# Attention on one core: softplus's logarithm moved to the end of ScalarE's step

## The edit

In ScalarE's list `log1p` goes from the second place, with lag 5, to the last place, with lag 4. It now runs in the step in which its exponential was taken, after the router's exponentials of another sequence, and no longer between the first and the second pair of gelus of the next sequence.

```diff
-            unrolled(SEQS, (4, gelu((0, 1))), (5, log1p), (7, route.copy(act)), (3, copy), (6, primed), (4, gelu((2, 3))),
-                     (4, exp_minus_abs), (7, route.exps(act)))
+            unrolled(SEQS, (4, gelu((0, 1))), (7, route.copy(act)), (3, copy), (6, primed), (4, gelu((2, 3))),
+                     (4, exp_minus_abs), (7, route.exps(act)), (4, log1p))
```

## The computation

```python
q = heads(softplus(gelu(x @ q_w1.T + q_b1) @ q_w2.T + q_b2))
k = heads(softplus(gelu(x @ k_w1.T + k_b1) @ k_w2.T + k_b2))
v = heads(gelu(x @ v_w.T + v_b))
g = heads(gelu(x @ g_w.T + g_b))
z = 1 / (einsum('bhcn,bhc->bhn', q, k.sum(-1)) * SCALE + dim)
out = (einsum('bhnm,bhdm->bhdn', einsum('bhcn,bhcm->bhnm', q, k), v) * SCALE + v) * z
y = (out * g) @ p_w.T + p_b        # added to x; then LayerNorm and top-2 routing for the experts
```

## Where the time went without the edit

| | us |
|---|---|
| median of 3 runs (range) | 1547.44 (1546.04 to 1548.15) |
| the profiled execution | 1547.07 |
| its span in the trace | 1545.3 |
| PE busy | 1278.4 (83%) |
| VectorE (DVE) busy | 1081.3 (70%) |
| GpSimd (POOL) busy | 936.0 (61%) |
| ScalarE (ACT) busy | 778.7 (50%) |
| attention, full steps: busy of 30.00 us, from 950 to 980 | PE 29.44, ACT 29.18, DVE 27.00, POOL 22.73 |

### Its profile

How to read it: one execution, slowest core, us unless ns; L and a number is a source line. 1 busy time by engine, 2 the same in 40 slices (tenths; PEclk the granted TensorE clock), 3 DMA queues, 4 the chain that set the end, 5 groups by cost and what they waited for, 6 DMA issues and landing times. The chain is left out here.

```text
span 1545.3 us, 27281 instructions
## 1 busy us (share of the span) xinstructions
PE 1278.4 (83%) x7480; PEld 1027.0 (66%) x7480; DVE 1081.3 (70%) x3072; ACT 778.7 (50%) x1163; POOL 936.0 (61%) x746
## 2 busy tenths in 40 slices
PE   3565659888719999999997389999639999999994
PEld 1333437666618888888886156666528888888884
DVE  4999958787736666666674359997636666766662
ACT  4656447666404444444442389999224444444441
POOL 3666416888743766666666207777635666666665
PEclk9888869999959999999999689999559999999997
DMA  4000001121245666666663202222156666666663
GB/s 151 1 0 0 1 7 48 60 62 55 74 147 137 146 146 146 145 145 145 146 146 47 60 14 78 83 70 63 63 173 137 144 145 148 145 146 146 146 127 34
DMA packets 135226, 149.76 MB, mean 97 GB/s; under 512 B 25714, under 2 KB 98418, under 8 KB 135156
## 3 DMA queue, kind: packets, MB, share of 16 engines
q1 hardware_dynamic: 81604, 110.00, 24.1%
q0 software_dynamic: 53120, 37.79, 17.4%
q10 hardware_dynamic: 432, 1.15, 0.2%
HBM read 97.87 MB, written 51.00 MB: 96 GB/s over the span
## 5 line engine op out<-in xcount | busy, mean ns | idle before, releaser
L1060 ACT ACTIVATE experts_gelu<-bank,experts_b_bg 128x512 f32<-128x512 f32 x312 | 214.6, 688 | 416.5 <-PE bank L1008 413.9
L986 POOL DMA_INDIRECT residual_rows<-experts_y_tm,experts_places x156 | 249.0, 1596 | 154.6 <-DVE experts_y_tm L1102 78.1
L986 POOL DMA_INDIRECT out<-experts_y_tm,experts_places x156 | 248.4, 1592 | 155.1 <-DVE experts_y_tm L1102 82.8
L1031 PEld LDWEIGHTS bank<-experts_w_down,experts_hidden 128*128 128x128 f32 x2496 | 290.4, 192 | 9.8 <-issue 2.7
L1031 PE MATMUL bank<-experts_w_down,experts_hidden 128*128 128x128 f32 x2496 | 291.3, 275 | 1.9 <-issue 1.9
L1089 DVE SCALAR_TENSOR_TENSOR experts_hidden<-bank,experts_b_bg,experts_gelu 128x512 f32<-128x512 f32 x312 | 227.1, 748 | 53.3 <-ACT experts_gelu L1060 48.5
L1006 PE MATMUL bank<-experts_x_high,experts_w_up_high 128*128 128x512 f32 x624 | 261.0, 418 | 0.0
L1008 PE MATMUL bank<-experts_x_high,experts_w_up_low 128*128 128x512 f32 x624 | 248.2, 398 | 0.0
L1007 PE MATMUL bank<-experts_x_low,experts_w_up_high 128*128 128x512 f32 x624 | 247.8, 397 | 0.0
L692 POOL DMA_INDIRECT expert_rows_in<-cmix_r_normed,cmix_slot_lists x128 | 130.0, 1015 | 37.7 <-issue 37.1
L692 POOL DMA_INDIRECT expert_rows_in<-attn_r_normed,attn_slot_lists x128 | 125.3, 979 | 44.8 <-issue 39.2
(11 more groups left out here) (277 smaller groups left out, 2346.1 us busy)
## 6 DMA issues: line engine op xcount, KB each, us to landing
experts_w_up<-in_moe_up SPq DMA_DIRECT2D x78, 512.0 KB, 4.2
experts_w_down<-in_moe_down SPq DMA_DIRECT2D x78, 320.0 KB, 3.0
experts_x_tm<-expert_rows_in SPq DMA_DIRECT2D x78, 264.0 KB, 3.9
expert_rows_in<-filler_rows SPq DMA_DIRECT2D x18, 264.0 KB, 2.5
residual<-in_x SPq DMA_DIRECT2D x16, 256.0 KB, 2.9
residual_rows<-residual SPq DMA_DIRECT2D x16, 256.0 KB, 2.3
residual<-residual_rows SPq DMA_DIRECT2D x16, 256.0 KB, 3.1
out<-residual SPq DMA_DIRECT2D x16, 256.0 KB, 2.4
```

What stands on the lines that cost most here:

```text
L986: pool.indirect_dma_start(res, bass.IndirectOffsetOnAxis(ap=ids[b][:, j:j + 1], axis=0), yt[b][:, j, :], None, compute_op=ALU.add).then_in ...
L1031: last = pe.matmul(psY[b][:, j * P:(j + 1) * P], hd[b][:, c, j * P:(j + 1) * P], wd[b][:, c * P:(c + 1) * P], start=c == 0, stop=c == HID - 1)
L1060: act.activation(gl[c % 2][:], psG[c % 2][:], ACT.Gelu, bias=bu[b][:, HID + c:HID + c + 1]).then_inc(gelu_done, 1)
```

## A guess before measuring

It took ScalarE and PE to bound full steps before, and a loop through both of about 14.3 us after. Full steps add 12 to 13 us, filling perhaps 5, the end little: 17 us more, 1564.5 us, range 1556 to 1571.

## Timing with the edit

Slower: a run takes 0.96% more time than it did.

| | before | after |
|---|---|---|
| median, us (range) | 1547.80 (1546.04 to 1548.77) | 1561.93 (1560.31 to 1564.37) |
| span of the profiled execution | 1545.3 | 1560.0 |
| ScalarE busy, us | 778.7 | 761.2 |

The medians differ by 14.1 us. The ratio of the runs of both kernels is 1.0096, with a 95% interval of 1.0083 to 1.0108: the kernel after is slower by 13 to 17 us, though ScalarE has 15 instructions and 17.5 us of work less.

The account below looks back on a forecast made before the run.

Parts of the forecast that it names:

- full steps: Attention's full steps: each goes from 13.1 to about 14.3 us; ten to eleven of them add 12 to 13 us.
- PE's part: PE from `up(2)` to the end of the second products: 7.3 us less some 0.6 waiting for VectorE's rows, 6.7.
- The sum of the ring: Loop from one gelu of q through PE and ScalarE to the next: 14.2 to 14.3 us, against about 12.0 before.
- The added part: ScalarE, between the exponential and the next gelu of q: a new Ln load of 1.3 us and a logarithm of 1.0.
- The opening step: Attention's full steps: ScalarE and PE are both almost always busy, and a step takes about 13.1 us.
- The strongest way to the other side: PE's real work from `up(2)` is much shorter, steps fall to some 12.5 us, kernel 1538 us; chance of faster 0.07.
- The filling: Attention's filling steps, where the first gelus also wait for the logarithm: perhaps 5 us more.
- the end: The end of attention: changes little.
- the wait of 1.14 us for the router's transposes: Rival tested on ScalarE: this wait costs the time; filling it saves about 0.9 us a step, kernel 1551 us; no chance given.

## Looking back

### Why the prediction was right

The measured outcome, 14.1 us slower, has one main cause. Attention runs in steps, one sequence after another, each engine with a fixed list. With the logarithm and its table load put between the exponential and the next sequence's gelu of q, they became part of a ring (a way from one instruction to the same one of the next sequence) that runs through ScalarE and PE. That ring takes 14.29 us a step, where a step had taken 13.11 us, and twelve full steps give 14.1 us. The other parts of the two traces, 2.8 us more and 2.2 us less, nearly cancel.

- The prediction said that PE cannot start the third of its four products of x before the gelu of q, that the second products, the absolute values and the exponential hang on that in this order, and that the logarithm would now stand in front of the next gelu. It held. In the trace after, PE stands idle for 1.64 us before that product in a full step, and the start times around the ring add up to 14.29 us. Two experiments show it as a cause. With the Exp load moved out of the ring by a useless exponential of 128x1, the kernel took 1545.0 us with more work on ScalarE. With PE's two bias products left out, PE's part of the ring became 1.14 us shorter and so did the step, from 14.29 to 13.15 us.
- The sum of the ring was forecast at 14.2 to 14.3 us (0.8 + 6.7 + 0.6 + 3.8 + 2.3) and measured at 14.29. PE's part was 6.58 us where 6.7 was taken: 0.6 us had been subtracted for a wait that the row before gives as 0.40 us, and the stretch became 0.72 us shorter. The added part was 2.37 us where 2.3 was taken. The table load is the row's 1.28 us, 1.30 us to the start of what follows. The Trainium skill (ScalarE: Activation LUTs, "What ACT_TABLE_LOAD costs") gives 1283 ns for the load, and by that the trace agrees. It also gives a drain that makes a switch 2.66 us; by that, an estimate, the ring would have grown by 3.7 us and not by 2.4. Here the measurement decides.
- The opening step, that ScalarE and PE bound the kernel in the full steps, was wrong. It read their busy times, 29.18 and 29.44 us of 30. VectorE, with 27.00 us of 30, was the one that waited for no other engine from 935 to 1030 us, and one pass over its list took 13.09 us. With the logarithm replaced in the old order by an Identity that needs no load, ScalarE had 2.6 us less to do in a step and the step stayed at 13.08 us. And the two times that VectorE lost 0.29 and 0.32 us in the kernel before, a step took 13.38 and 13.42 us; in the kernel after, the same delays left the steps at 14.28 or 14.29 us. So the load that the change saves had nothing to give in a full step. The forecast number did not suffer, because the new ring is longer than what any engine's own list takes. The Trainium skill (Perfetto Trace Analysis, "Identifying the Most-Contended Engine") names the engine of the highest occupancy; by that it would have been ScalarE, with VectorE behind it, and the runs show otherwise.
- The strongest way to the other side, 1538 us with steps of 12.5 us, rests on the same error: where ScalarE was relieved of two loads the step still took 13.08 us, one pass over VectorE's list.
- The parts of the sum were less good than the sum. The filling (the three first steps) was forecast at 5 us more and measured at 2.8 (41.30 to 44.10 us); full steps were counted as ten to eleven and are twelve, 14.1 us where 12 to 13 were forecast; the end was said to change little and became 0.8 us shorter. Together that makes 16.1 us in the traces where 17 were forecast, so two errors of about 2 us in part cancelled, which is luck. Another 1.4 us less lie in front of and behind these steps, which the change does not touch; the spans differ by 14.7 us and the medians by 14.1. The filling is the term that was most mis-sized. Its first two intervals grew by 3.1 and 4.2 us and its third shrank by 4.6 us. Both traces have a stretch at half clock in it, in the third interval before and in the second after, so the intervals do not compare one by one. What the logarithm alone adds there is not shown.
- That the wait of 1.14 us for the router's transposes, which the logarithm used to cover, was the cost is excluded: with another copy put into it, it shrank to 0.16 us and the kernel still took 1561.9 us.

### What to carry to other kernels

In a software pipeline, an instruction that is moved on one in-order engine changes which round trips it lies on: go around each ring from an instruction to its own next turn, through the other engines, and add start to start, before counting what the engine saves. An operation whose result is needed late belongs in the time in which this engine would wait for another, and so does a table load. To find what sets the step, look at who waits and not at the highest busy share. Here one engine, VectorE, waited for no other before the change, and it set the step; after the change PE waited for ScalarE and ScalarE for PE in turn, VectorE waited too, and a ring through the first two set it.

### What the runs showed of the hardware that I had not expected

- Removing work on ScalarE helped where nothing had been expected, in the filling. With the logarithm replaced by an Identity in the old order, the second products of the third step took 1.16 us each time and not 2.08, the mean granted clock from 890 to 920 us was 0.96 and not 0.81, and the three filling intervals took 34.8 us and not 41.3. PE was busy for 28.53 of these 30 us and for 26.46 in the kernel before. Which of the two is cause and which effect, the runs do not separate.
- Exp and Ln each got a load of their own in every step (1041.45 and 1043.94 in the kernel after), three loads a step with the Gelu load. The forecast counted on that. The Trainium skill (ScalarE: Activation LUTs, "Table sets: the hidden batching unit") names a set that holds both; by it, an estimate, the Ln load would fall away and the ring would be 1.3 us shorter, 13.0 us, which is below one pass over VectorE's list. The trace shows the second load in all 16 sequences, and a kernel that does with one was not run.
